# Two attentions and an expert layer on one core: value copies split over steps, a weight load's wait split, one addition moved to GpSimd

**Profiler page.** The page is one execution under the profiler, slowest core; times in us unless marked ns, Lnnn a source line. Parts: engine busy times, 40 slices in busy tenths (PEclk is TensorE's granted clock), DMA queues, the critical chain, the costliest instruction groups (busy, mean ns, idle before and its releaser), DMA issues. The chain is left out here.

```text
span 1200.7 us, 30031 instructions
## 1 busy us (share of the span) xinstructions
PE 1003.9 (84%) x9738; PEld 696.9 (58%) x9738; DVE 832.1 (69%) x2418; ACT 807.0 (67%) x1547; POOL 690.9 (58%) x1016
## 2 busy tenths in 40 slices
PE   5998888999984399999999999925998898994465
PEld 3565555556653278888888887713555555552244
DVE  5678888888886166665566666646999999984701
ACT  4897888889863166666666666615899888984032
POOL 5115555656577256666676666648577666433463
PEclk9999999999995599999999999966999999996579
DMA  5354645544339866666776666353355565423320
GB/s 148 96 169 135 195 129 175 167 125 129 103 113 357 294 204 217 231 207 210 222 226 223 228 207 210 100 147 92 104 148 135 132 151 130 103 62 122 99 80 27
DMA packets 157785, 190.69 MB, mean 159 GB/s; under 512 B 17137, under 2 KB 124308, under 8 KB 152640
## 3 DMA queue, kind: packets, MB, share of 16 engines
q1 hardware_dynamic: 146112, 168.57, 47.1%
q0 software_dynamic: 10624, 20.15, 5.2%
q10 hardware_dynamic: 896, 0.08, 0.1%
HBM read 122.32 MB, written 55.66 MB: 148 GB/s over the span
## 5 line engine op out<-in xcount | busy, mean ns | idle before, releaser
L1626 POOL DMA_INDIRECT y<-ex_ys,ex_xe x156 | 153.5, 984 | 118.5 <-ACT ex_ys L1662 80.6
L1711 DVE TENSOR_TENSOR ex_h<-ex_up,ex_sg 128x512 f32<-128x512 f32 x156 | 104.1, 687 | 140.8 <-ACT ex_sg L1679 140.6
L459 POOL DMA_INDIRECT xe<-at_rows,at_dest x128 | 126.1, 985 | 57.3 <-issue 55.6
L1679 ACT ACTIVATE ex_sg<-ex_gp 128x512 f32<-128x512 f32 x156 | 93.9, 602 | 74.6 <-PE ex_up L1946 74.5
L1651 ACT CAST ex_hh<-ex_h 128x512 fp32r<-128x512 f32 x156 | 95.6, 619 | 52.6 <-DVE ex_h L1711 52.6
L1637 POOL TENSOR_TENSOR ex_hl<-ex_h,ex_hh 128x512 fp32r<-128x512 f32 x78 | 99.9, 1316 | 28.3 <-ACT ex_hh L1651 27.2
L1269 PE MATMUL at_sc<-held_km,at_qt 64*64 64x512 f32 x512 | 92.1, 627 | 20.5 <-DVE at_pr L1137 19.2
L700 ACT ACTIVATE at_pr<-at_pr 128x1024 f32<-128x1024 f32 x64 | 68.5, 1070 | 47.6 <-DVE at_pr L598 47.4
L1279 PEld LDWEIGHTS at_pp<-held_ident,at_pr 128*128 128x128 f32 x512 | 55.5, 142 | 66.0 <-ACT at_pr L1208 66.0
L810 PEld LDWEIGHTS at_pp<-held_ident,at_pr 128*128 128x128 f32 x512 | 55.1, 141 | 61.0 <-ACT at_pr L700 46.0
L1208 ACT ACTIVATE at_pr<-at_pr 128x1024 f32<-128x1024 f32 x64 | 67.8, 1059 | 33.6 <-DVE at_pr L1137 33.6
(11 more groups left out here) (331 smaller groups left out, 2810.3 us busy)
## 6 DMA issues: line engine op xcount, KB each, us to landing
ex_wg<-w SPq DMA_DIRECT2D x39, 1024.0 KB, 5.6
ex_wo<-w SPq DMA_DIRECT2D x39, 512.0 KB, 3.7
w<-at_wout SPq DMA_DIRECT2D x24, 512.0 KB
ex_xe<-xe SPq DMA_DIRECT2D x39, 258.0 KB, 3.5
at_vd<-at_vq SPq DMA_DIRECT2D x64, 128.0 KB
at_vd<-in_ctx SPq DMA_DIRECT2D x32, 256.0 KB, 5.0
at_yq<-y SPq DMA_DIRECT2D x16, 512.0 KB, 5.6
rows<-at_rows SPq DMA_DIRECT2D x16, 512.0 KB, 3.0
```

What stands on the lines that cost most here:

```text
L459: nc.gpsimd.indirect_dma_start(xe_d, bass.IndirectOffsetOnAxis(ap=dest[g % 2][:, k, j:j + 1].bitcast(U32), axis=0), rows[g % RR][:, j, k, ...
L1626: nc.gpsimd.indirect_dma_start(y_d, bass.IndirectOffsetOnAxis(ap=xe[n % R][:, j, D:].bitcast(U32), axis=0), ys[n % 2][:, j, :], None, boun ...
L1679: nc.scalar.activation(sg[f % 2][:, :], gp[f % 2][:, :], ACT.Silu).then_inc(silu_done, 1)
L1711: tt(h[n % 2][:, f, :], up[f % 2][:, :], sg[f % 2][:, :], ALU.mult).then_inc(h_done, 1)
```

**Timings so far.**

| what | value |
| --- | --- |
| median of 3 runs (lowest, highest) | 1200.67 us (1198.65, 1202.43) |
| the profiled execution: time, span | 1202.4 us, 1200.7 us |
| busy over the span: TensorE, VectorE, ScalarE, GpSimd | 84%, 69%, 67%, 58% |
| first attention, 200 to 300 us: the same four, us busy | 92.05, 82.83, 87.60, 61.30 |
| second attention, 860 to 960 us: the same four, us busy | 90.04, 96.28, 88.62, 70.72 |
| granted TensorE clock, 860 to 960 us | 1.00 |
| copies into `vb`: first attention (L762), second (L1236) | 64 each, median 511 ns and 497 ns |
| first and last products with `vb`, first attention (L884) | 36.6 us, 352.8 us |
| first and last products with `vb`, second attention (L1305) | 833.0 us, 1087.3 us |

**Task.**

```python
x = x + xattn0(layernorm(x), ctx, ctx, Wq, bq, Wk, bk, Wv, bv, Wo, bo)  # projected q, k, v
x = x + ffn0(layernorm(x))            # top 2 of 8 experts, their outputs weighted and summed
x = x + xattn1(layernorm(x), ctx, ctx)  # no projections: ctx itself is keys and values
x = x + ffn1(layernorm(x))            # top 1 of 8 experts
```

```python
attn = softmax(q @ k.T / sqrt(8)); out = attn @ v
```

**Change tried.** It does four things.

- In both attentions the four copies into `vb` are no longer made in one step: the two for `b = 0` are made in one step and the two for `b = 1` in the next. In the first attention they move from slot 1 to slot 3 of the quad before and slot 0; in the second from slot 2 to slots 2 and 3. The semaphore now counts two for a quad.
- In the first attention TensorE and ScalarE take the transposed context (`ct`) and the values (`vq`) ahead of the transposed tokens (`xt`).
- Between first attention and experts the load of the first gate and up weights (`load_gates`) waits for the stores of the 16 pieces that it reads; the first two chunks of tokens are loaded then, and only behind them the queue waits for the last 8 pieces and loads the third weight (`wo`).
- In the second attention the addition of the summed expert output to `x` is made by GpSimd, at the head of its step, instead of by VectorE.

```diff
--- before.py
+++ after.py
@@ -390,7 +390,7 @@
                 sp.dma_start(ct_d.rearrange("d (g q) -> g d q", q=QW)[g], ct[g % 2][:, :]).then_inc(ct_stored[g % 2], 16)
             g = quad_at(s, 2, PREP)
             if g is not None:
-                at_least(sp, vb_ready, g - 1)
+                at_least(sp, vb_ready, (g - 1) * 2)
                 sp.wait_ge(v_ready, g + 1)
                 for copy in range(2):
                     for b in range(2):
@@ -698,11 +698,6 @@
             if has(n):
                 act.wait_ge(sub_done, n * 2 + 2)
                 nc.scalar.activation(pr[n % 2][:, :, :], pr[n % 2][:, :, :], ACT.Exp).then_inc(exp_done, 1)
-            g = quad_at(s, 1, PREP)
-            if g is not None:
-                act.wait_ge(xt_done, g + 1)
-                at_least(act, q_done, g)
-                nc.scalar.copy(xt[:, :], ta[:, :]).then_inc(xt_ready, 1)
             g = quad_at(s, 0, PREP)
             if g is not None:
                 act.wait_ge(ct_done, g + 1)
@@ -714,6 +709,11 @@
                 act.wait_ge(v_done, g + 1)
                 at_least(act, vd_in[g % 2], (g // 2) * 64)
                 nc.scalar.copy(vq[g % 2][:, :, :], tb[:, :].rearrange("p (t d) -> p t d", d=D)).then_inc(v_ready, 1)
+            g = quad_at(s, 1, PREP)
+            if g is not None:
+                act.wait_ge(xt_done, g + 1)
+                at_least(act, q_done, g)
+                nc.scalar.copy(xt[:, :], ta[:, :]).then_inc(xt_ready, 1)
             g = quad_at(s, 2, PREP)
             if g is not None:
                 act.wait_ge(k_done, g + 1)
@@ -750,17 +750,16 @@
                 at_least(act, w_stored[n % WR], (n // WR) * 16)
                 nc.scalar.copy(wout[n % WR][:, 0, :], piece_out(n)).then_inc(high_ready, 1)
 
-            g = quad_at(s, 1, 1)
-            if g is not None:
-                act.wait_ge(vd_in[g % 2], (g // 2 + 1) * 64)
-                at_least(act, da_done, (g - 1) * QUAD)
-                if g < 2:
-                    act.wait_ge(made.vb_set, 4)
-                for b in range(2):
+            for b, g in enumerate((quad_at(s, 3, 1), quad_at(s, 0, 0))):
+                if g is not None:
+                    act.wait_ge(vd_in[g % 2], (g // 2 + 1) * 64)
+                    at_least(act, da_done, (g - 1) * QUAD)
+                    if g < 2:
+                        act.wait_ge(made.vb_set, 4)
                     for half in range(2):
                         src = vd[g % 2][:, :, b, :].rearrange("p t (h two d) -> p t h two d", two=2, d=HD)[:, :, :, half, :]
                         ins_ = nc.scalar.activation(vb[g % 2][:, :, b, :, half * HD:(half + 1) * HD], src, ACT.Copy, scale=c.halves[:, half:half + 1])
-                ins_.then_inc(vb_ready, 1)
+                    ins_.then_inc(vb_ready, 1)
 
             n = s + N2
             if has(n):
@@ -810,13 +809,6 @@
                         ins_ = nc.tensor.transpose(pp[g][:, h, :], pr[n % 2][:, a:a + 2, :].rearrange("p h k -> p (h k)"), c.ident[:, :])
                     ins_.then_inc(pt_done, 1)
 
-            g = quad_at(s, 1, PREP)
-            if g is not None:
-                pe.wait_ge(xn_ready, (g + 1) * QUAD)
-                at_least(pe, qt_ready, g)
-                for t in range(QUAD):
-                    ins_ = nc.tensor.transpose(ta[:, t * P:(t + 1) * P], xn[g % 2][:, t, :], c.ident[:, :])
-                ins_.then_inc(xt_done, 1)
             g = quad_at(s, 0, PREP)
             if g is not None:
                 pe.wait_ge(c_in[g % 2], (g // 2 + 1) * 16)
@@ -831,6 +823,13 @@
                 for t in range(QUAD):
                     ins_ = nc.tensor.matmul(tb[:, t * P:(t + 1) * P], ct[g % 2][:, t * P:(t + 1) * P], c.w4[:, 2, :], start=True, stop=True)
                 ins_.then_inc(v_done, 1)
+            g = quad_at(s, 1, PREP)
+            if g is not None:
+                pe.wait_ge(xn_ready, (g + 1) * QUAD)
+                at_least(pe, qt_ready, g)
+                for t in range(QUAD):
+                    ins_ = nc.tensor.transpose(ta[:, t * P:(t + 1) * P], xn[g % 2][:, t, :], c.ident[:, :])
+                ins_.then_inc(xt_done, 1)
             g = quad_at(s, 2, PREP)
             if g is not None:
                 pe.wait_ge(v_ready, g + 1)
@@ -878,7 +877,7 @@
                 n = s - 1
                 if has(n):
                     pe.wait_ge(pt_ready, n * 2 + 2)
-                    pe.wait_ge(vb_ready, n // QUAD + 1)
+                    pe.wait_ge(vb_ready, (n // QUAD + 1) * 2)
                     for b in range(2):
                         for h in range(HP):
                             ins_ = nc.tensor.matmul(da[32 * (h % 4):32 * (h % 4) + 32, h // 4, b * LEN:(b + 1) * LEN],
@@ -929,6 +928,7 @@
 
     made.scattered = [(scattered[g % RR], (g // RR + 1) * 16 * TOPK * QUAD) for g in range(QUADS - RR, QUADS)]
     made.w_stored = [(w_stored[k], 3 * E // WR * 16) for k in range(WR)]
+    made.gates_stored = [(w_stored[k], len(range(k, 2 * E, WR)) * 16) for k in range(WR)]
     made.table_ready, made.filled = (tab.step, 17), (filled, 16 * (E + 1))
     return made
 
@@ -1051,6 +1051,15 @@
     def _(pool):
         pool.wait_ge(*before.weights_ready)
         for s in range(FIRST, LAST):
+            n = s + ST
+            if has(n) and n >= HEAD:
+                g, j = divmod(n, QUAD)
+                pool.wait_ge(ysum_ready, n + 1 - HEAD)
+                pool.wait_ge(x_in[g % XR], (g // XR + 1) * 16)
+                if n == HEAD:
+                    pool.wait_ge(x2_ready, HEAD)
+                x = xq[:, g % XR, j, :]
+                nc.gpsimd.tensor_tensor(x, x, yq[g % YR][:, j, 0, :], ALU.add).then_inc(x2_ready, 1)
             n = s + YS
             if has(n) and n >= HEAD:
                 g, j = divmod(n, QUAD)
@@ -1115,16 +1124,13 @@
             n = s + ST
             if has(n):
                 g, j = divmod(n, QUAD)
-                dve.wait_ge(x_in[g % XR], (g // XR + 1) * 16)
                 x = xq[:, g % XR, j, :]
                 if n < HEAD:
+                    dve.wait_ge(x_in[g % XR], (g // XR + 1) * 16)
                     dve.wait_ge(y_in[g % YR], (g // YR + 1) * 16)
                     nc.vector.scalar_tensor_tensor(x, yq[g % YR][:, j, 0, :], c.w[:, 0, n:n + 1], x, ALU.mult, ALU.add).then_inc(half_summed, 1)
                     dve.wait_ge(half_summed, n + 1)
                     nc.vector.scalar_tensor_tensor(x, yq[g % YR][:, j, 1, :], c.w[:, 1, n:n + 1], x, ALU.mult, ALU.add).then_inc(x2_ready, 1)
-                else:
-                    dve.wait_ge(ysum_ready, n + 1 - HEAD)
-                    nc.vector.tensor_tensor(x, x, yq[g % YR][:, j, 0, :], ALU.add).then_inc(x2_ready, 1)
             n = s + 1
             if has(n):
                 for b in range(2):
@@ -1226,15 +1232,14 @@
                 act.wait_ge(lg_done, g + 1)
                 at_least(act, lg_read, g)
                 nc.scalar.activation(lgs[:, :], lg[:, :], ACT.Identity, bias=c.lgb[:, :]).then_inc(lgs_ready, 1)
-            g = quad_at(s, 2, 1)
-            if g is not None:
-                act.wait_ge(vd_in[g % 2], (g // 2 + 1) * 32)
-                at_least(act, da_done, (g - 1) * QUAD)
-                for b in range(2):
+            for b, g in enumerate((quad_at(s, 2, 1), quad_at(s, 3, 1))):
+                if g is not None:
+                    act.wait_ge(vd_in[g % 2], (g // 2 + 1) * 32)
+                    at_least(act, da_done, (g - 1) * QUAD)
                     for half in range(2):
                         src = vd[g % 2][:, :, b, :].rearrange("p t (h two d) -> p t h two d", two=2, d=HD)[:, :, :, half, :]
                         ins_ = nc.scalar.activation(vb[g % 2][:, :, b, :, half * HD:(half + 1) * HD], src, ACT.Copy, scale=c.halves[:, half:half + 1])
-                ins_.then_inc(vb_ready, 1)
+                    ins_.then_inc(vb_ready, 1)
             n = s + N2
             if has(n):
                 g, j = divmod(n, QUAD)
@@ -1582,25 +1587,33 @@
                 sp.wait_ge(y_stored[n % 2], (n - R) // 2 * 64 + 64)
             sp.dma_start(xe[n % R][:, :, :], xe_d[bass.ds(start, CHUNK), :].rearrange("(p s) w -> p s w", s=S)).then_inc(xe_in[n % R], 16)
 
-        def load_weights(n):
+        def load_gates(n):
             e = sp.value_load(c.table[0:1, 1, n:n + 1], min_val=0, max_val=E - 1)
             at_least(sp, f1_done, (n - WR + 1) * FC)
             sp.dma_start(wg[n % WR][:, :, :, :].rearrange("p w k f -> p (w k f)").bitcast(F32),
                          w_d[bass.ds(e, 1), :, 0:4 * FF].rearrange("e p f -> p (e f)")).then_inc(wg_in[n % WR], 16)
+            return e
+
+        def load_weights(n, e=None):
+            if e is None:
+                e = load_gates(n)
             at_least(sp, yt_done, n - WR + 1)
             sp.dma_start(wo[n % WR][:, :, :].rearrange("p k f -> p (k f)").bitcast(F32),
                          w_d[bass.ds(e, 1), :, 4 * FF:].rearrange("e p f -> p (e f)")).then_inc(wo_in[n % WR], 16)
 
```

(7 more changed lines are left out.)

**Effect.** New time over old: 0.9877, so faster.

| what | before | changed |
| --- | --- | --- |
| median of 5 runs | 1202.43 us | 1187.44 us |
| lowest, highest | 1198.65, 1203.48 | 1184.50, 1191.77 |
| span of the profiled execution | 1200.7 us | 1182.8 us |
| TensorE, VectorE, ScalarE, GpSimd busy | 84%, 69%, 67%, 58% | 85%, 70%, 68%, 61% |

The ratio is 0.9877, with a 95% interval of 0.9856 to 0.9898: 15.0 us, 1.2% faster.

What follows compares the result with a forecast made beforehand. VectorE was taken to bound the second attention (busy 96.28 of 100 us), ScalarE and VectorE in turns the first. Gains of 8 + 6 + 4 = 18 us gave 1183 us, range 1171 to 1195 us.

Steps and rivals of the forecast that it cites:

- The first attention, forecast 6 us: First attention: two value copies in each of two steps fit ScalarE's and VectorE's waits; 0.4 us a quad, 6 us.
- later normalised tokens give some back: First attention: the normalised tokens come later and take back part of the gain; no size given.
- The start of the experts, forecast 4 us: Between the stages: fills and scatters land near 400 us, so first chunk and experts come about 4 us earlier.
- The second attention, forecast 8 us: Second attention: addition moved off VectorE and value copies split on ScalarE; up to 10 us, counted as 8 us.
- the count: Second attention: the addition takes 0.20 us of VectorE's order in about 50 loop steps, up to 10 us.
- ScalarE's split in the second attention: Second attention: four value copies in one step make ScalarE late; splitting lets it follow a shorter step; no separate size.
- The named way to a slower kernel: Both attentions: GpSimd's addition holds VectorE's statistics, copies hold transposes; 1 us in each of 32 quads; about 1214 us; slower 0.03.
- Its other half: First attention: the copies in slot 0 hold the tokens' transposes; no size of its own.

**Why the prediction was right, and where a term of it was too large.**

**The total.** The forecast was the sum of three gains, 6 us in the first attention, 4 us at the start of the experts and 8 us in the second attention. 18 us were forecast, 1183 us with a range of 1171 to 1195; the kernel went from 1202.43 to 1187.44 us, 15.0 us less. The cause is three gains in three places, none of which hides another: the first attention 6.6 us, the start of the experts 4.6 us, the loop of the second attention 5.5 us less 1.0 us at its entry. Undoing them one at a time (the first attention's copies and order, the load's wait, the addition on GpSimd) moved the ratio to the kernel before from 0.9877 to 0.9937, 0.9915 and 0.9920. The three differences add up to 1.4%, and the whole change is worth 1.2%, each with an interval of 0.2% or more to either side.

**The first attention, forecast 6 us: the size came out, by luck, since the reason was half of it.** The prediction said that two value copies in each of two steps fit into ScalarE's and VectorE's waits, and that later normalised tokens give some back. With the split alone they gave back more than all: a quad took 21.67 us beside 21.34 with neither part of the edit, since TensorE waited up to 1.5 us, 0.7 before, for the tokens' last normalised tile, which stands behind the two copies of slot 0. The new order alone, context and values ahead of the tokens, was worth nothing either (21.38 us), since the step behind the four copies became longer. The split, the only reason given, by itself made the stage 5.2 us longer. Together they gave 20.77 us, 0.57 us a quad: VectorE's waits for TensorE's products, 17.3 us in 160 before, were 19.6 with the split alone, 16.6 with the order alone and 12.5 with both. The order gives TensorE the values' work to do while ScalarE makes the copies that the split has put there: TensorE's wait for that tile is 0.7 us with both.

**The start of the experts, forecast 4 us: right, 4.6 us.** The first gate weights waited for stores that they do not read, and the chunk of tokens stood behind them in the queue. With that wait and order put back the first chunk was loaded 4.36 us later and the ratio was 0.9915. The stretch from the last product of the first attention to the experts' first transpose varies by some 3 us from one profiled kernel to the next (51.2 to 54.7 us with this part, 55.8 and 56.9 without), so the last digits of the match say little.

**The second attention, forecast 8 us: this term was too large; its loop gave 5.5 us and its entry took 1.0.** The step that failed is the count: 0.20 us in each of about 50 steps, up to 10 us, of which 8 were counted, with no price for what would take the other 2. The move of the addition to GpSimd is the cause of all that the loop gained (with the addition back on VectorE a quad took 16.64 us as before, with it on GpSimd 16.23, so 0.41 us a quad and not 0.80). A quad has four steps, from one of VectorE's reciprocals to the next: 4.10, 4.08, 4.12 and 4.34 us before, and 3.90, 3.88, 4.12 and 4.34 with the change. Only two of four became shorter.

- In the third step VectorE's addition of the residual (`at_res`), a two-input operation, now meets GpSimd's sum of the expert outputs nearly from its start and takes 0.54 us. Alone it takes 0.29, and in this step of the kernel before, where GpSimd's sum had begun 0.28 us ahead of it, it took 0.33. The 0.21 us more cancel the 0.20. With GpSimd's sum held until the residual was done, that step fell to 3.88 us; the overlap then came up in another step of the quad, with the same 0.54 us, and the quad stayed at 16.24. The Trainium skill says in SBUF — State Buffer, section "SBUF: two separate sides", that VectorE and GpSimd share one pair of ports, that an operation of VectorE with two SBUF inputs needs it against a GpSimd operation that reads SBUF, and that whoever starts first keeps it for its whole instruction while the other fully blocks. The trace agrees that such an operation is held and that a one-input one is not (`at_st`, read from one tensor, stays at 0.28 us beside a GpSimd operation). It differs in the length of the hold: GpSimd's sum had 0.39 us left when `at_res` started, and the hold was 0.25 us, by GpSimd's spans as the trace has them.
- The fourth step is not set by VectorE's work. VectorE waits ahead of its reciprocal there, for TensorE: 0.17 us before the change, 0.24 with it. From the start of the exponential to that reciprocal runs a chain of 4.37 us: exponential, four small operations on ScalarE, the last of which normalises the tokens, then TensorE's transposes, products and turned logits (the router's logits, transposed). With the normalised tokens put two places forward on ScalarE, and no work of VectorE's changed, the wait was gone, the step fell from 4.34 to 4.00 us and the loop by 3.5 us more.
- At the entry GpSimd's additions lengthen the filling of the pipeline: 19.4 us beside 18.4 before, and 18.1 with the addition on VectorE.

**ScalarE's split in the second attention, counted as what lets it follow a shorter step: not needed.** With its four copies in one step a quad took the same 16.23 us and the ratio was 0.9884 (0.9849 to 0.9919).

**The named way to a slower kernel** had GpSimd's addition hold VectorE's statistics behind GpSimd's norm chain, which computes the layer norms' scales and shifts once a quad. It did not: GpSimd still idled 2.05 us ahead of that chain, and VectorE's statistics of `x`, which need the addition, had no wait in 100 us. Its other half, the copies that hold the tokens' transposes, was real: with the split alone the step where it acts took 6.15 us beside 5.36. What took it away was the new order, which the prediction did not weigh.

**What to carry to other kernels.**

When an engine is busy 96% of a stretch, its relief still has to be read step by step: compare the lengths of the repeating steps, and find in each the wait that ended last, since one step of four can belong to a chain that the engine only joins. Work moved from VectorE to GpSimd is not free of VectorE: look for VectorE's operations with two inputs in SBUF that overlap GpSimd's, and count what each is stretched by. Two edits that are each worth nothing or less alone can be worth 2.7% of a quad together, when one puts work ahead of what an in-order engine waits for and the other gives that engine something else to do meanwhile, so undo them one by one before either is judged.

**What the runs showed of the hardware that was not expected.**

A VectorE `TENSOR_TENSOR` of 128x128 f32 on two SBUF tensors (`at_res`) took 0.29 us alone and 0.52 to 0.55 us where a GpSimd `TENSOR_TENSOR` of 0.46 us had begun 0.06 to 0.09 us ahead of it. When the GpSimd operation had begun 0.28 us ahead, as in the kernel before, it took 0.33 us: a meeting that cost 0.04 us became one of 0.25 us by a shift of 0.2 us.

```profile
906.95 0.46 POOL L1109 TENSOR_TENSOR at_yq<-at_yq 128x128 f32<-128x128 f32 x1
907.23 0.33 DVE L1188 TENSOR_TENSOR at_res<-at_on,at_xq 128x128 f32<-128x128 f32 x1
```

These two are from the timeline of the kernel before. The ten traces have 118 meetings in which the GpSimd operation had begun 0.01 to 0.29 us ahead, and in each of them `at_res` ended 0.60 to 0.61 us behind the start of the GpSimd operation, however late it started itself (it took 0.32 to 0.60 us). So what such a meeting costs can be worked out from the two starts alone: about 0.61 us, less the lead of the GpSimd operation, less the 0.29 us that `at_res` takes by itself. Where GpSimd had begun 0.34 to 0.38 us ahead with its addition to `x`, `at_res` took its 0.29 us, though GpSimd's operation still had some 0.1 us to run by the trace.
